# Weights relaid in long runs for each block and partition, x loaded first, and the first two token groups projected together

## The edit

The host lays every weight out so that each block (a 256-column block, or a head) holds one contiguous run for each partition: 16 KB instead of 1 KB pieces for a block of Wqa, 6 KB instead of 512-byte pieces for a head's part of Wqb. Wkva becomes two blocks with a semaphore each. SyncE asks for the first two x tiles ahead of the constants, GpSimd's queue waits for the first x tile before it asks for weights, and the tables are asked for after the second tile is normalized. The first two groups go through the units in turn (unit j of group 0, unit j of group 1), with group 0's and 1's transposed x held in parts of `act` that are not in use yet. From group 2 on the order is that of before.

```diff
@@ -61,13 +61,16 @@
                    dynamic_dma_scratch_size=16384)
 
     x_in = nc.dram_tensor("x", [NSEQ, S, D], F32, kind="ExternalInput")
-    wqa = nc.dram_tensor("wqa", [D, QL], F32, kind="ExternalInput")
-    qln = nc.dram_tensor("qln", [QL], F32, kind="ExternalInput")
-    wqb = nc.dram_tensor("wqb", [QL, NH * (DN + DR)], F32, kind="ExternalInput")
-    wkva = nc.dram_tensor("wkva", [D, KVL + DR], F32, kind="ExternalInput")
-    kvln = nc.dram_tensor("kvln", [KVL], F32, kind="ExternalInput")
-    wkvb = nc.dram_tensor("wkvb", [KVL, NH * (DN + DV)], F32, kind="ExternalInput")
-    wo = nc.dram_tensor("wo", [NH * DV, D], F32, kind="ExternalInput")
+
+    wqa = nc.dram_tensor("wqa", [6, 128, 16 * 256], F32, kind="ExternalInput")
+    qln = nc.dram_tensor("qln", [128, 12], F32, kind="ExternalInput")
+    wqbn = nc.dram_tensor("wqbn", [NH, 128, 12 * 128], F32, kind="ExternalInput")
+    wqbp = nc.dram_tensor("wqbp", [NH // 2, 128, 12 * 128], F32, kind="ExternalInput")
+    wkva0 = nc.dram_tensor("wkva0", [128, 16 * 256], F32, kind="ExternalInput")
+    wkva1 = nc.dram_tensor("wkva1", [128, 16 * 320], F32, kind="ExternalInput")
+    kvln = nc.dram_tensor("kvln", [128, 4], F32, kind="ExternalInput")
+    wkvb = nc.dram_tensor("wkvb", [NH, 128, 4 * 256], F32, kind="ExternalInput")
+    wo = nc.dram_tensor("wo", [4, 128, NH * 512], F32, kind="ExternalInput")
     fac = nc.dram_tensor("fac", [8, D, D], F32, kind="ExternalInput")
     fbias = nc.dram_tensor("fbias", [D], F32, kind="ExternalInput")
     identc = nc.dram_tensor("identc", [128, 128], BF16, kind="ExternalInput")
@@ -131,7 +134,7 @@
     bsta = on(ph, "bsta", [128, 24], F32, "right")
     mva = on(ph, "mva", [128, 2], F32, "right")
     rs1 = on(ph, "rs1", [128, 2], F32, "right")
-    wa_v = wa_bf[:].rearrange("p (k c) -> p k c", c=2112)
+    act_v = act[:].rearrange("p (a t) -> p a t", t=S)
     ph.close()
 
 
@@ -327,26 +330,42 @@
         tensor_heads(e)
         tensor_last(e)
 
-    def unit_cols(u):
-
-        return 1536 + 256 * u if u < 2 else 256 * (u - 2)
+    def place(gi, u):
+
+        if gi < 2:
+            return u + 2 * gi if u < 2 else 4 + 2 * (u - 2) + gi
+        return 8 * gi + u
+
+    def turned(gi, kb, t0, t1):
+
+        if gi < 2:
+            return act_v[:, kb, 1536 + 256 * gi + t0:1536 + 256 * gi + t1]
+        return ln1T[gi % 2][:].rearrange("p (k t) -> p k t", t=256)[:, kb, t0:t1]
+
+    def unit_at(u):
+
+        return (4096 * u, 320 if u == 1 else 256) if u < 2 else (9216 + 4096 * (u - 2), 256)
+
+    def weight(u, kb, c):
+
+        base, run = unit_at(u)
+        return wa_bf[:, base + run * kb + c:base + run * kb + c + 128]
 
     def tensor_unit(e, gi, u):
-        i = 8 * gi + u
+        i = place(gi, u)
         bo = 512 * (i % 4)
         if u == 0:
             e.wait_ge(s_tL_ev, 8 * (gi + 1))
-        if gi == 0 and u != 1:
-            e.wait_ge(s_wa[0 if u == 0 else u - 1], 16)
+        if gi == 0:
+            e.wait_ge(s_wa[u], 16)
         if i >= 4:
             e.wait_ge(s_uev, i - 3)
             e.wait_ge(s_usq, i - 3)
         for half in range(2):
-            co = unit_cols(u) + 128 * half
             for kb in range(16):
                 ins = e.matmul(out=psA[:, bo + 256 * half:bo + 256 * half + 256],
-                               lhsT=wa_v[:, kb, co:co + 128],
-                               rhs=ln1T[gi % 2][:, kb * 256:(kb + 1) * 256],
+                               lhsT=weight(u, kb, 128 * half),
+                               rhs=turned(gi, kb, 0, 256),
                                start=(half == 0 and kb == 0), stop=(half == 1 and kb == 15))
         ins.then_inc(s_u, 1)
 
@@ -364,9 +383,11 @@
 
     def tensor_kpe(e, gi):
         e.wait_ge(s_kt, 2 * gi)
+        if gi == 2:
+            e.wait_ge(s_rq, 3)
         for kb in range(16):
-            ins = e.matmul(out=psB[:, 512:768], lhsT=wa_v[:, kb, 1984:2112],
-                           rhs=ln1T[gi % 2][:, kb * 256:(kb + 1) * 256],
+            ins = e.matmul(out=psB[:, 512:768], lhsT=weight(1, kb, 192),
+                           rhs=turned(gi, kb, 0, 256),
                            start=(kb == 0), stop=(kb == 15))
         ins.then_inc(s_kp, 1)
 
@@ -377,9 +398,10 @@
                  start=True, stop=True).then_inc(s_krot, 1)
 
     def tensor_sumk(e, gi):
-        e.wait_ge(s_usq, 8 * gi + 2)
+        e.wait_ge(s_usq, place(gi, 1) + 1)
         if gi > 0:
             e.wait_ge(s_rk, 2 * gi - 1)
+        if gi > 1:
             e.wait_ge(s_rq, 2 * gi - 1)
         for j in range(4):
             ins = e.matmul(out=psB[:, 0:256], lhsT=ones_sq[:],
@@ -387,24 +409,62 @@
                            start=(j == 0), stop=(j == 3))
         ins.then_inc(s_sumk, 1)
 
+    def sumq_at(gi):
+
+        return 768 if gi == 1 else 256
+
     def tensor_sumq(e, gi, j):
-        e.wait_ge(s_usq, 8 * gi + 3 + j)
-        if j == 0:
+        i = place(gi, 2 + j)
+        bo = sumq_at(gi)
+        e.wait_ge(s_usq, i + 1)
+        if j == 0 and gi == 0:
+            e.wait_ge(s_rk, 3)
+        elif j == 0 and gi == 1:
+            e.wait_ge(s_kt, 4)
+        elif j == 0:
             e.wait_ge(s_rk, 2 * gi + 1)
         for half in range(2):
-            ins = e.matmul(out=psB[:, 256:512], lhsT=ones_sq[:],
-                           rhs=sqb[j % 2][:, half * 256:half * 256 + 256],
+            ins = e.matmul(out=psB[:, bo:bo + 256], lhsT=ones_sq[:],
+                           rhs=sqb[i % 2][:, half * 256:half * 256 + 256],
                            start=(j == 0 and half == 0), stop=(j == 5 and half == 1))
         ins.then_inc(s_sumq, 1)
 
-    def tensor_proj(e):
+    def tensor_first_groups(e):
+
         for k in range(2):
             for g in range(4):
                 tensor_turn1(e, k, g)
-        for gi in range(NG):
+        tensor_unit(e, 0, 0)
+        tensor_unit(e, 0, 1)
+        tensor_kpe(e, 0)
+        for g in range(4):
+            tensor_turn1(e, 2, g)
+        tensor_sumk(e, 0)
+        for g in range(4):
+            tensor_turn1(e, 3, g)
+        tensor_unit(e, 1, 0)
+        tensor_krot(e, 0)
+        tensor_unit(e, 1, 1)
+        tensor_kpe(e, 1)
+        tensor_sumk(e, 1)
+        for j in range(6):
+            tensor_unit(e, 0, 2 + j)
+            if j == 0:
+                tensor_krot(e, 1)
+            else:
+                tensor_sumq(e, 1, j - 1)
+            tensor_unit(e, 1, 2 + j)
+            tensor_sumq(e, 0, j)
+            if 1 <= j < 5:
+                k, g = 4 + (j - 1) // 2, 2 * ((j - 1) % 2)
+                tensor_turn1(e, k, g)
+                tensor_turn1(e, k, g + 1)
+
+    def tensor_proj(e):
+        tensor_first_groups(e)
+        for gi in range(2, NG):
             tensor_unit(e, gi, 0)
-            if gi > 0:
-                tensor_sumq(e, gi - 1, 5)
+            tensor_sumq(e, gi - 1, 5)
             tensor_unit(e, gi, 1)
             tensor_kpe(e, gi)
             tensor_sumk(e, gi)
@@ -445,7 +505,7 @@
             e.wait_ge(s_ot_ev, turns_before(n - 1, s))
             if k == 0:
                 e.wait_ge(s_lnr, 4 * n)
-                e.wait_ge(s_wp[pr % 2], 32 * (pr // 2 + 1))
+                e.wait_ge(s_wp[pr % 2], 16 * (pr // 2 + 1))
             elif k == 1:
                 e.wait_ge(s_kx, 4 * n + 4)
             else:
@@ -790,17 +850,34 @@
         e.tensor_mul(out=sinR[:, ts:ts + 256], in0=sinR[:, ts:ts + 256],
                      in1=rq[:, ts:ts + 256]).then_inc(s_cr, 1)
 
-    def vector_proj(e):
-        for k in range(2):
+    def vector_first_groups(e):
+        for k in range(4):
             vector_stats(e, k)
             vector_norm(e, k)
-        for gi in range(NG):
+        for gi in range(2):
+            vector_kpe(e, gi)
+            for u in range(2):
+                vector_ckv(e, gi, u)
+            vector_krot(e, gi)
+        for j in range(6):
+            for gi in range(2):
+                vector_qa(e, gi, j)
+                if j in (0, 2):
+                    if gi == 0:
+                        vector_stats(e, 4 + j // 2)
+                    else:
+                        vector_norm(e, 4 + j // 2)
+
+    def vector_proj(e):
+        vector_first_groups(e)
+        for gi in range(2, NG):
             if gi + 1 < NG:
                 vector_stats(e, 2 * gi + 2)
                 vector_norm(e, 2 * gi + 2)
             vector_kpe(e, gi)
-            if gi > 0:
-                vector_tables(e, gi - 1)
+            if gi == 2:
+                vector_tables(e, 0)
+            vector_tables(e, gi - 1)
             for u in range(2):
                 vector_ckv(e, gi, u)
             vector_krot(e, gi)
@@ -1002,10 +1079,17 @@
         e.activation(out=rs1[:, 1:2], in_=rs1[:, 0:1], func=AF.Exp, scale=-0.5).then_inc(s_rs1, 1)
 
     def scalar_square(e, gi, u):
-        i = 8 * gi + u
+        i = place(gi, u)
         bo = 512 * (i % 4)
         e.wait_ge(s_u, i + 1)
-        if u == 0 and gi > 0:
+        if gi < 2 and u < 2:
+            if gi == 1:
```

(134 more changed lines are left out.)

## What the kernel has to compute

```python
# D = 2048, 16 heads, query rank 1536, key/value rank 512, 128 + 64 rotary, values 128
h = layernorm(x)
q = rmsnorm(h @ Wqa, q_ln) @ Wqb           # [.., 16, 192], the last 64 rotated
ckv = h @ Wkva                             # [.., 512 + 64]
kv = rmsnorm(ckv[..., :512], kv_ln) @ Wkvb # [.., 16, 128 + 128]
k_pe = rope(ckv[..., 512:])                # one for all heads
attn = softmax(causal([q_nope, q_pe] @ [k_nope, k_pe].T * 192 ** -0.5))
x = x + concat_heads(attn @ v) @ Wo
h = layernorm(x)
x = x + einsum('btd,rde->bte', h, factors) / sqrt(8) + bias
```

## Baseline

| | |
|---|---|
| time, 3 runs | 3194.57, 3377.7 and 3662.86 us (median 3377.7) |
| the profiled execution's own time | 3194.36 us |
| its span, slowest core / all cores | 3192.8 us / 3180.0 to 3192.8 us |
| mean granted TensorE clock of the cores | 0.990 to 0.994 |
| busy share of the span: TensorE, VectorE, ScalarE, GpSimd | 96%, 44%, 37%, 13% |
| GpSimd's DMA queue: packets, MB, share of 16 engines' span | 159312, 212.36, 39.0% |
| SyncE's DMA queue | 68656, 154.52, 14.0% |

### Profiler output for the unedited kernel

The page is one execution under the profiler, slowest core; times in us unless marked ns, Lnnn a source line. Parts: engine busy times, 40 slices in busy tenths (PEclk is TensorE's granted clock), DMA queues, the critical chain, the costliest instruction groups (busy, mean ns, idle before and its releaser), DMA issues.

```text
span 3192.8 us, 62563 instructions; the slowest of 8 cores (3180.0 to 3192.8 us)
## 1 busy us (share of the span) xinstructions
PE 3056.1 (96%) x22360; PEld 1848.7 (58%) x22360; DVE 1400.5 (44%) x2894; ACT 1194.2 (37%) x1793; POOL 415.3 (13%) x369
## 2 busy tenths in 40 slices
PE   4999999899999999998999999999899999999998
PEld 3899999555555555554555555555444444444444
DVE  2445454355545454544545454554233333333332
ACT  1333333155555655554555655556200000000000
POOL 1111000111111111111111111100011111111111
PEclk9999999999999999999999999999999999999999
DMA  9423443457777677797877777641822222222221
GB/s 196 117 98 129 119 100 74 44 83 126 129 138 120 122 136 128 126 211 149 148 126 127 125 127 130 123 84 44 287 93 93 106 93 79 93 93 106 93 78 55
DMA packets 228260, 370.88 MB, mean 116 GB/s; under 512 B 108864, under 2 KB 184640, under 8 KB 198656
## 3 DMA queue, kind: packets, MB, share of 16 engines
q0 software_dynamic: 159312, 212.36, 39.0%
q1 hardware_dynamic: 68656, 154.52, 14.0%
HBM read 340.63 MB, written 78.91 MB: 131 GB/s over the span
## 4 chain that ended last, share of the span: by engine, by line
PE 88%; DVE 4%; issue 3%; SPq 3%; DMA 2%; ACT 1%; another core or an unknown queue 0%; DVEq 0%; ACTq 0%
PE psA L347 14%; PE psB L683 14%; PE psA L656 13%; PE psB L492 9%; PE psB L589 7%; PE psA L571 6%; PE psA L569 6%; PE psB L456 5%; PE psB L520 4%; PE psB L435 3%; SPq L1193 1%; PE psB L361 1%; PE psB L368 1%; PE psB L671 1%; PE psB L478 1%
## 5 line engine op out<-in xcount | busy, mean ns | idle before, releaser
L1113 ACT ACTIVATE ptpool<-psA 128x1024 bf16<-128x1024 f32 (+2 forms) x640 | 573.3, 896 | 550.8 <-PE psA L571 546.2
L347 PE MATMUL psA<-ln1T,wa_bf 128*128 128x256 bf16 x4096 | 476.0, 275 | 14.5 <-DMA wa_bf<-wqa 12.9
L683 PE MATMUL psB<-f_g,ln2T 128*128 128x512 bf16 x2048 | 452.7, 382 | 6.6 <-DMA f_g<-f_s 5.3
L656 PE MATMUL psA<-act,otp 128*128 128x512 bf16 x2048 | 453.5, 380 | 1.1 <-ACT otT L1102 1.1
L347 PEld LDWEIGHTS psA<-ln1T,wa_bf 128*128 128x128 bf16 x4096 | 402.1, 99 | 64.5 <-issue 15.4
L569 PE MATMUL psA<-QnT,KnT 128*128 128x512 bf16 (+3 forms) x1280 | 438.7, 348 | 0.0
L571 PE MATMUL psA<-QpeT,kpeT 65*128 65x512 bf16 (+3 forms) x1280 | 433.5, 349 | 0.0
L492 PE MATMUL psB<-act,wqbnh 128*128 128x512 bf16 x1536 | 395.9, 380 | 18.8 <-DVE QnT L842 14.0
L589 PEld LDWEIGHTS psB<-Vh,ptpool 128*128 128x128 bf16 x4352 | 288.6, 98 | 136.3 <-issue 48.2
L589 PE MATMUL psB<-Vh,ptpool 128*128 128x129 bf16 x4352 | 353.2, 220 | 10.0 <-DVE ptpool L909 3.2
L683 PEld LDWEIGHTS psB<-f_g,ln2T 128*128 128x128 bf16 x2048 | 201.4, 98 | 252.6 <-issue 14.6
(11 more groups left out here) (105 smaller groups left out, 3088.1 us busy)
## 6 DMA issues: line engine op xcount, KB each, us to landing
acc_f<-fac POOLq DMA_DIRECT2D x128, 1024.0 KB, 8.5
xs<-x SPq DMA_DIRECT2D x32, 1024.0 KB, 7.2
xr<-x SPq DMA_DIRECT2D x32, 1024.0 KB, 4.9
out<-xr SPq DMA_DIRECT2D x32, 1024.0 KB, 3.8
ot_s<-otT SPq DMA_DIRECT2D x32, 512.0 KB, 4.8
otp<-ot_s SPq DMA_DIRECT2D x15, 1024.0 KB, 7.6
wqbnh<-wqb POOLq DMA_DIRECT2D x32, 384.0 KB, 8.5
wo_s<-wo POOLq DMA_DIRECT2D x16, 512.0 KB, 6.4
```

The lines of the kernel that those rows point to most:

```text
L347: ins = e.matmul(out=psA[:, bo + 256 * half:bo + 256 * half + 256], lhsT=wa_v[:, kb, co:co + 128], rhs=ln1T[gi % 2][:, kb * 256:(kb + 1) * ...
L656: ins = e.matmul(out=psA[:, g * 512:(g + 1) * 512], lhsT=ot[:, hh, (i % 2) * 128:(i % 2) * 128 + 128], rhs=wo_v[:, g, hh, :], start=(hh == ...
L683: ins = e.matmul(out=psB[:, g * 512:(g + 1) * 512], lhsT=ln2T[i % 2][:, kb * 128:(kb + 1) * 128], rhs=f_g[g][:, kb * 512:(kb + 1) * 512], ...
L1113: e.activation(out=ptpool[:, po:po + w], in_=psA[:, so:so + w], func=AF.Exp).then_inc(s_pt, 1)
```

## Timing with the edit

New time over old: 0.9971, so close to no change.

The changed kernel takes 0.9971 of the time before (95% interval 0.9962 to 0.998): nine runs of it took 3183.37 to 3189.97 us (median 3185.92), six of the kernel before 3192.23 to 3201.81 us (median 3196.2). That is 9 to 10 us of the 31 that were forecast. The profiled execution took 3185.43 us, and its slowest core (core 5) spans 3183.9 us.

The account below looks back on a forecast made before the run. The prediction took TensorE, busy 96% of the span, to bound the kernel, except in the first 100 us, where the weights' arrival set group 0's end. Its sum was 3194 - 30 (start) - 1 (heads) = 3163 us, between 3140 and 3198.

Parts of the forecast that it names:

- the 30 us forecast for the start: First two token groups: their six pairs of units end at 102 us, 30 us sooner than 132.33.
- The step that failed: Projection start: key/value units of both groups through at about 52 us, needing two more x tiles than 43 us covered.
- the forecast's step: First two groups, after the key/value units: six pairs of units at 8.3 us a pair take 50 us.
- The reason given for that pace: Pairs of units: longer runs should bring a weight block in well under 8.3 us.
- TensorE and not the weights would set the pace of the pairs: Pairs of units in the first two groups: TensorE, not DMA, sets the pace, 8.3 us a pair.
- The second term that failed: Heads: fewer, longer packets for each head's loads gain 1 us; TensorE's only listed DMA wait was the table reload, 4.2 us.
- The first transposes were forecast at 16 us: Kernel start: with x asked for first, TensorE's first transposes begin at about 16 us instead of 34.71.

## Looking back

### Why the prediction was wrong: late x and tables took the place of late weights

The main cause: the change took away TensorE's waits for weights in the first two token groups (12.9 us in core 1 of the kernel before), and x tiles 2 and 3 and the rotary tables, asked for late and served slowly beside the weights, put as much lost time in their place. Of the 30 us forecast for the start, 13.3 came (heads begin at 589.7 us instead of 603.0, mean of the cores). With these tiles and tables asked for at the start, at unchanged bytes, the kernel took 3170.85 us, 21.7 us below the kernel before timed beside it, where the change alone is 10.3 us below. Its heads began at 575.8 us (mean of the six cores at full clock), so 27.2 of the 30 us were there to be had.

1. The step that failed is the one that put the key/value units of both groups through at about 52 us. It allowed for the bytes of two more x tiles, but not for when they are asked for, nor for what share of the DMA engines they get. The units were through at 72.16 us. Tiles 2 and 3 and the two tables were asked for between 19.9 and 26.2 us and landed one after another, at 35.02, 45.23, 54.49 and 63.97 us (core 5). These four loads of 1 MiB ran at 4.19 MB / 44 us = 95 GB/s, out of some 220 GB/s that the profile counts in all (weights by the bytes written after the cast). SyncE's queue had asked for nothing between 5.6 and 19.9 us: x has two buffers here, tile 2 goes into that of tile 0 once tile 0 is normalized, and the tables stood behind tile 3.

2. From there on the forecast's step held: six pairs of units took 118.37 - 72.16 = 46.2 us (forecast 50), with no wait for weights. So at the start the size of the gain was off, and by one term: 72.16 instead of 52. The reason given for that pace did not hold, though. It was that longer runs bring in a block of weights in well under 8.3 us. The six blocks of Wqa landed at 41.45, 50.84, 60.42, 69.94, 79.16 and 85.58 us (core 5), 8.8 us apart on the mean, where before they landed 8.3 us apart, from 52.01 to 93.73 us (core 1). TensorE did not wait because the blocks were ahead of it, and the late units made that lead longer. With x and tables early, and units from 58.44 us on, the lead still sufficed.

3. The order of the program made the late loads dear. ScalarE takes tile 3's standard deviation before it copies tile 2's transposes, so TensorE stood 9.43 us although tile 2 was normalized at 40.28 us; VectorE stood 13.31 us for the tables. After the hole the granted clock was 0.50, the lower of the two levels (1.2 GHz), and two units took 6.13 and 5.32 us instead of 3.66: 4.1 us more.

4. That TensorE and not the weights would set the pace of the pairs was right, but short pieces would have served about as well here. With Wqa and Wkva back in short pieces the heads began at 588.0 us. With the groups one after the other they began at 591.9 us. With x first alone, and neither of these, they began at 600.1 us. So the earlier x pays only where weights no longer set group 0's end, and either of the other two parts is enough for that. The last of these kernels differs in one thing more, the old layout of the small vectors, which held its first statistics until 22.49 us instead of 13.54; but its units waited for weights until 85.26 us.

5. Long runs also shift the split between the queues. The last table landed 37.7 us after its issue beside long runs, and 16.7 us beside short ones, where in turn a block of Wkva came 17.22 us late. The Trainium skill (DMA: Bandwidth & Descriptors, "Queues, rings and completion order") says that a DMA engine takes its queues in turn, one whole packet from each. That agrees with a split that moves with the size of the pieces (95 against 4.19 MB / 23.5 us = 178 GB/s for SyncE's loads), and with the packets counted while several of SyncE's loads were waiting: 154 of weights and 156 of SyncE's in 10 us beside long runs, and 381 and 351 beside short ones, of some 0.6 KB against 7.4 KB. Where SyncE's queue had little to move the weights got more: from 20 to 28 us beside short pieces, while SyncE's queue was only filling, the counts were 1300 and 143.

6. The second term that failed is that of the heads: 1 us of gain was forecast from fewer packets, and 5.3 us were lost, 4.4 of them in head 16 (the first of the second sequence). There the second sequence's activations and tables are loaded again, and TensorE waited 6.8 us for tables instead of 3.8. Head weights that land sooner let GpSimd's queue go on with 1 MiB factor loads: one every 13 us or so through the reload, where before one stood 30 us behind the weights. With those sums put off to later heads, head 16 took 60.7 us instead of 70.5, and the kernel took 3171.66 us, 20.9 us below the kernel before. With the head weights alone back in short pieces head 16 took 65.8 us. The forecast had looked at who waits in the heads, and not at what a faster queue would start next.

7. The first transposes were forecast at 16 us and began at 20.00: VectorE's first statistics waited until 13.54 us for the small constants, which are asked for behind x.

Left open: how much of the 12 to 14 us that the early loads won at the start belongs to the x tiles and how much to the tables, since one run moved both. The changed kernel's timeline suggests that neither alone would have won much. With tile 3 early and the tables as they were, the rotary product still stands at 64.71 us and the same work behind it. With the tables early and tile 3 as it was, the unit that began at 56.47 us (6.13 us) and the work behind it (one unit of 3.66 us, 1.91 us for the rotary columns) end at an estimated 68 us instead of 72.16. (In one queue, though, a tile that moves also moves the tables behind it.) Also, head 16 took 62.0 us in one kernel with the heads of before, against 66.1, so of its 4.4 us of loss the part that is the layout's alone isn't sharp. Where the factor sums happen to stand at the reload is the likely reason; no run moved that alone.

### What to carry to other kernels

When a wait for one load is filled with other work, list what that work needs, when it is asked for, and which queue brings it: the next load in line becomes the wait. Where the DMA engines are full, ask early for the loads that many steps depend on: asked for at 26 us, the 1 MiB table here landed 37.7 us later, behind three other loads. Before a background load is made faster, look at what its queue does next, and keep that out of the stretch where the foreground is short of bandwidth.

### What the runs showed of the hardware

Pieces of 1 KB instead of 16 KB in one queue took the other queue's rate from about 95 to 178 GB/s on the same 16 DMA engines, while the last weight block landed later, at 96.54 us (core 6) instead of 85.58 us (core 5). With several loads waiting in both queues each moved about as many packets as the other in 10 us, whatever their size: 154 and 156 with long pieces, 381 and 351 (core 6) and 373 and 375 (core 0) with short ones.

In one execution of the kernel with early x and tables, cores 2 and 3 were granted a mean clock of 0.81 and 0.80 from 50 to 250 us, while TensorE was busy without a gap; core 1, as busy, had 1.00. From 60 to 70, 100 to 110, 150 to 160 and 200 to 210 us core 3 had 0.81 each time, which is neither of the two levels (0.50 and 1.00, or 1.2 and 2.4 GHz) seen elsewhere. The units of these two cores took 4.38 us instead of 3.66, and they began the heads at 611.5 and 614.0 us where the other six began at 575.8. The windows of core 3:

```profile
50.00:250.00 200.00, 200.00 (x1573) 166.57 (x1572) 74.38 (x129) 51.88 (x108) 20.79 (x32) 0.80 0.39 113
250.00:300.00 50.00, 50.00 (x472) 44.60 (x470) 26.15 (x47) 16.54 (x35) 11.03 (x16) 0.97 0.37 132
```

What sets it off isn't known; a second run of the same kernel took nearly as long (3199.4 us), with cores 4 and 5 the slowest.
